# Reordered statistics, sums and tail in a fused cross-attention and mixture-of-experts kernel

## What was changed

Seven edits. The statistics of context groups 2 and 3 are taken in pieces of four or five tiles between the chunks, and the checks of the score range move one or two chunks later. TensorE runs filler products (`keep_busy`, results unused) before the first scores and in the tail. The wide-range branch becomes a loop over query tiles instead of eight copies. In the loop the sums of a run two steps behind instead of one, so that only the step of the swap moves them, and the remainder is summed at step 20 of each pair. The stored heads are projected before the last sums. The tail goes in two halves of four tiles: last heads added, statistics, scales and transposes for each half, with the experts of the first half begun before the second half is ready; the norms zf and the start of acc move to GpSimd; the softmax of two is a tanh. The dummy first `down` is gone, and the first two pairs of expert halves are unrolled.

```diff
...
+        LAST_AT = [[0, 1, 2, 3], [4, 5, 7, 2]]
+        TURN_AT = [3, 5]
...
+            for c in range(QC):
+                pool.wait_ge(late_scaled, c + 1)
+                for k in range(4 * c, 4 * c + 4):
+                    ins = pool.tensor_scalar(tiles(zf)[:, k, :], tiles(x1)[:, k, :], neg_mean[:, k:k + 1], rstd[:, k:k + 1],
+                                             ALU.add, ALU.mult)
+                ins.then_inc(zf_ready, 1)
+                pool.wait_ge(zf_ready, c + 1)
+                n = slice(c * BANK, (c + 1) * BANK)
+                pool.tensor_tensor(acc[:, n], x1[:, n], zf[:, n], ALU.add).then_inc(acc_ready, 1)
...
-            deviations(4, 2 * STAT_T, STAT_T, eps_ln, 1.0)
             for i in range(3, CHUNKS):
                 affine(i)
+                if i == 4:
+                    deviations(4, 2 * STAT_T, STAT_T, eps_ln, 1.0)
+                if i == 7:
+                    deviations(5, 3 * STAT_T, STAT_T, eps_ln, 1.0)
                 second_part(i - 2)
                 evacuate(i - 1)
-                if i == 4:
-                    deviations(5, 3 * STAT_T, STAT_T, eps_ln, 1.0)
...
+            act.preload_act_table(ACT.Sqrt)
+            def late_deviations(c):
+                s = slice(4 * c, 4 * c + 4)
+                act.wait_ge(var_ready, 6 + c)
+                nc.scalar.activation(sd[:, s], tmp[:, 0, s], ACT.Sqrt, bias=eps_ln, scale=1.0 / DIM).then_inc(sd_ready, 1)
+                nc.scalar.activation(sd[:, QT + 4 * c:QT + 4 * c + 4], tmp[:, 0, s], ACT.Sqrt, bias=eps_late,
+                                     scale=(1.0 + EPS_RMS) / DIM).then_inc(sd_ready, 1)
+            def take_turned(c):
                 act.wait_ge(xs_turned, c + 1)
-                nc.scalar.activation(xnT[:, c * BANK:(c + 1) * BANK], banks[:, 2 + c, :], ACT.Copy, scale=C("ns"))\
+                nc.scalar.activation(xnT[:, c * BANK:(c + 1) * BANK], banks[:, TURN_AT[c], :], ACT.Copy, scale=C("ns"))\
                   .then_inc(xn_ready, 1)
-            act.wait_ge(top_ready, 1)
-            nc.scalar.activation(wt2[:, :, 1], wt2[:, :, 0], ACT.Exp).then_inc(ratio_ready, 1)
-            act.preload_act_table(ACT.Silu)
-            with act.Fori(0, 2 * EXPERTS) as r:
+            def silu(r):
                 for u in range(2):
                     act.wait_ge(up_gate_ready, 2 * r + u + 1)
                     nc.scalar.activation(sg[:, u, :], banks[:, 2 * u + 1, :], ACT.Silu).then_inc(silu_ready, 1)
+            late_deviations(0)
+            take_turned(0)
+            late_deviations(1)
+            act.preload_act_table(ACT.Silu)
+            silu(0)
+            take_turned(1)
+            silu(1)
+            act.wait_ge(top_ready, 1)
+            nc.scalar.activation(wt2[:, :, 1], wt2[:, :, 0], ACT.Tanh, scale=0.5).then_inc(ratio_ready, 1)
+            with act.Fori(2, 2 * EXPERTS) as r:
+                silu(r)
...
+            def key_tiles(g, lo, hi):
+                dve.wait_ge(ctx_loaded[g], 16)
+                for t in range(g * STAT_T + lo, g * STAT_T + hi):
+                    ins = nc.vector.bn_stats(st6[:, t, :], ctx_in[:, t, :])
+                if hi == STAT_T:
+                    chain(ins)
+                    moments(g * STAT_T, STAT_T)
...
             split_chunk(0)
-            key_stats(2)
-            key_scales(2)
+            key_tiles(2, 0, 5)
             third_part(0)
             split_chunk(1)
             dve.wait_ge(gram_ready, 1)
             nc.vector.tensor_tensor(gram[:].rearrange("p (h d) -> p h d", d=HEAD),
                                     banks[:, 6, 0:DIM].rearrange("p (h d) -> p h d", d=HEAD),
                                     block.unsqueeze(2).to_broadcast([P, HEADS, HEAD]), ALU.mult).then_inc(gram_set, 1)
+            key_tiles(2, 5, 9)
             third_part(1)
             split_chunk(2)
+            key_tiles(2, 9, STAT_T)
+            third_part(2)
+            split_chunk(3)
+            key_scales(2)
...
+            key_tiles(3, 0, 5)
             third_part(3)
             split_chunk(4)
+            key_tiles(3, 5, 9)
+            third_part(4)
+            split_chunk(5)
+            key_tiles(3, 9, STAT_T)
+            third_part(5)
+            split_chunk(6)
+            key_scales(3)
...
-            take_sums(PAIRS - 1)
-            nc.vector.memset(hT[1], 0.0).then_inc(h_ready, 2)
...
+            take_sums(PAIRS - 1)
...
+            def add_last(c, hh, t):
+                u, k = QC * hh + c, 4 * c + t
+                if hh == 0:
+                    dve.wait_ge(last_projected, k + 1)
+                else:
+                    dve.wait_ge(last_added, k + 1)
+                ins = nc.vector.scalar_tensor_tensor(
+                    tiles(x1)[:, k, :], banks[:, LAST_AT[c][t], hh * DIM:(hh + 1) * DIM], r_last[:, t, u:u + 1],
+                    tiles(x1)[:, k, :], ALU.mult, ALU.add)
+                return ins.then_inc(last_added if hh == 0 else last_whole, 1)
+            def late_scales(c):
+                s = slice(4 * c, 4 * c + 4)
+                dve.wait_ge(sd_ready, 7 + 2 * c)
+                nc.vector.reciprocal(rstd[:, 0:2 * QT].rearrange("p (a t) -> p a t", a=2)[:, :, s],
+                                     sd[:, 0:2 * QT].rearrange("p (a t) -> p a t", a=2)[:, :, s]).then_inc(late_scaled, 1)
+                dve.wait_ge(late_scaled, c + 1)
+                for k in range(4 * c, 4 * c + 4):
+                    ins = nc.vector.tensor_scalar(tiles(xs)[:, k, :], tiles(x1)[:, k, :], neg_mean[:, k:k + 1],
+                                                  rstd[:, QT + k:QT + k + 1], ALU.add, ALU.mult)
+                ins.then_inc(xs_ready, 1)
+            add_last(0, 0, 0)
+            for t in range(1, 4):
+                add_last(0, 0, t)
+                add_last(0, 1, t - 1)
+            add_last(0, 1, 3)
+            dve.wait_ge(last_whole, 4)
+            stats(tiles(x1), 0, 4)
+            for t in range(4):
+                add_last(1, 0, t)
+            late_scales(0)
+            for t in range(4):
+                add_last(1, 1, t)
+            dve.wait_ge(last_whole, QT)
+            stats(tiles(x1)[:, 4:, :], 4, 4)
+            late_scales(1)
+            def hidden(r, u, half):
+                dve.wait_ge(up_ready, 2 * r + u + 1)
+                dve.wait_ge(silu_ready, 2 * r + u + 1)
+                nc.vector.tensor_tensor(hT[half][:, u, :], banks[:, 2 * u, :], sg[:, u, :], ALU.mult)\
+                  .then_inc(h_ready, 1)
+            for r in range(2):
+                for u in range(2):
+                    hidden(r, u, r)
...
+            add_expert(0, 0, 0)
+            for r in range(2, 4):
+                for u in range(2):
+                    hidden(r, u, r % 2)
+                add_expert(r - 1, 1 - r % 2, (r - 1) // 2)
+            with dve.Fori(2, EXPERTS) as e:
                 for half in range(2):
                     hidden(2 * e + half, 0, half)
                     hidden(2 * e + half, 1, half)
-                    add_expert(2 * e + half, 1 - half, e + half)
+                    add_expert(2 * e + half - 1, 1 - half, e + half - 1)
             nc.vector.memset(small[0:1, 8:9], 0.0).then_inc(acc_done, 1)
-            add_expert(2 * EXPERTS, 1, EXPERTS).then_inc(acc_done, 1)
+            add_expert(2 * EXPERTS - 1, 1, EXPERTS - 1).then_inc(acc_done, 1)
...
+            def keep_busy(n):
+                for _ in range(n):
+                    nc.tensor.matmul(banks[:, 6, :], W(W_Q), wts[:, 0:BANK], start=True, stop=True)
...
+            keep_busy(3)
             pe.wait_ge(v_taken, CHUNKS)
...
                     pe.wait_ge(max_loaded, 16 * 9 * (h + 1))
-                    for t in range(QT):
+                    nc.tensor.matmul(banks[:, 6, 0:1], W(W_Q), ident[:, 0:1], start=True, stop=True)
+                    with pe.Fori(0, QT) as t:
                         for lot in range(3):
                             pe.wait_ge(max_taken, 3 * (QT * h + t) + lot + 1)
+                            nc.tensor.matmul(banks[:, 6, 0:1], W(W_Q), ident[:, 0:1], start=True, stop=True)
                             for k in range(lot * 6 * BANK, min((lot + 1) * 6 * BANK, KEYS), BANK):
                                 w = min(BANK, KEYS - k)
-                                ins = nc.tensor.matmul(banks[:, k // BANK % 6, 0:w], q_head[0:ROWS, t * P:(t + 1) * P],
+                                ins = nc.tensor.matmul(banks[:, k // BANK % 6, 0:w], q_head[0:ROWS, bass.ds(t * P, P)],
                                                        kaug[0:ROWS, 1, k:k + w], start=True, stop=True)
...
+            def project_stored():
+                pe.wait_ge(attn_ready, QC)
...
-                new_pair = s if 0 < u < PAIRS else None
-                if new_pair == 2:
+                swap = s == 2 and 0 < u < PAIRS
+                if swap:
                     sums_b(g - 3)
-                    sums_rest(u - 1)
-                elif new_pair != 1 and 1 <= g <= ALL_STEPS:
```

(151 more changed lines are left out.)

41 lines of the change are left out of this document (8 added, 33 removed).

## What the kernel has to compute

```python
def attn(query, context, mask):                 # query is _layernorm(x)
    qn = _layernorm(query, qn_w, qn_b); cn = _layernorm(context, cn_w, cn_b)
    q, k, v = (_split_heads(a @ W.T + b) for ...)
    logits = where(mask, -inf, einsum('bhqd,bhkd->bhqk', q * SCALE, k))
    return merge(einsum('bhqk,bhkd->bhqd', softmax(logits), v)) @ Wo.T + bo
def ffn(x):                                     # x is _layernorm(x)
    xn = rms_norm(x, norm_scale)
    weights, ids = top 2 of softmax over xn @ w_router.T
    u, gate = split(xn @ w_up[id].T)
    return x + sum(weights * ((u * silu(gate)) @ w_down[id].T))
x = x + attn(_layernorm(x), ctx, mask)
return x + ffn(_layernorm(x))
```

## Where the time went without the edit

| what | value |
|---|---|
| median of three runs | 880.46 us (877.79 to 881.29) |
| the profiled execution: time, span | 879.85 us, 878.1 us |
| TensorE busy / VectorE / ScalarE | 800.3 / 769.5 / 720.6 us |
| opening, until the first score | 67.68 us |
| loop, until the last exponential of ScalarE ends | about 761 us |
| first expert product | 787.17 us |
| granted clock from 60 to 80 us, from 780 to 800 us | 0.58, 0.74 |
| TensorE / VectorE / ScalarE busy from 150 to 400 us | 236.9 / 239.5 / 238.6 us of 250 |

### One profiled run, no edit

One profiled execution on the slowest core, in us unless ns is written; L12 is line 12 of the kernel. 1 busy time (PEld: TensorE's weight loads), 2 busy tenths in 40 slices (PEclk: granted clock), 3 DMA queues, 4 the chain that ended last, 5 costly groups with the idle time before them and its releaser, 6 DMA issues.

```text
span 878.1 us, 13919 instructions
## 1 busy us (share of the span) xinstructions
PE 800.3 (91%) x5549; PEld 205.0 (23%) x5549; DVE 769.5 (88%) x1570; ACT 720.6 (82%) x537; POOL 34.4 (4%) x61
## 2 busy tenths in 40 slices
PE   3877999999999999999999999999999999869998
PEld 2551111111111111111111111111111111246665
DVE  6856989999999999999999999999999999875444
ACT  2677999899989999999999989998999899622221
POOL 5640000000000000000000000000000000000000
PEclk9996999999999999999999999999999999969999
DMA  7562300100010001000100010001000001000000
GB/s 203 139 205 81 114 21 1 60 2 1 1 60 1 1 1 61 1 1 7 55 1 1 17 45 1 2 21 40 3 1 1 4 13 32 1 0 25 24 24 24
DMA packets 23147, 28.48 MB, mean 32 GB/s; under 512 B 4570, under 2 KB 18686, under 8 KB 22282
## 3 DMA queue, kind: packets, MB, share of 16 engines
q1 hardware_dynamic: 23086, 27.63, 10.7%
HBM read 20.04 MB, written 6.91 MB: 31 GB/s over the span
## 4 chain that ended last, share of the span: by engine, by line
DVE 52%; ACT 22%; PE 21%; DMA 3%; issue 2%; SPq 1%; DVEq 0%
DVE ctx_in L841 24%; ACT probs L615 12%; DVE ctx_in L824 9%; ACT probs L610 7%; DVE probs L846 6%; PE banks L1099 5%; PE banks L1129 4%; DVE ctx_in L830 4%; PE banks L1256 3%; DVE ctx_in L835 3%; PE banks L1248 3%; PE banks L1250 3%; ACT probs L606 2%; DVE probs L882 2%; DMA kparts_dram<-probs 1%
## 5 line engine op out<-in xcount | busy, mean ns | idle before, releaser
L1129 PE MATMUL banks<-probs,v_all 128*9 128x512 f32 x3200 | 418.4, 597 | 5.1 <-DVE ctx_in L870 3.3
L610 ACT ACTIVATE probs<-banks 128x2048 f32<-128x2048 f32 x200 | 374.9, 1875 | 4.3 <-PE banks L1099 4.3
L841 DVE SCALAR_TENSOR_TENSOR ctx_in<-ctx_in 128x512 f32<-128x512 f32 x501 | 343.6, 686 | 4.6
L615 ACT ACTIVATE probs<-banks 128x1536 f32<-128x1536 f32 x200 | 290.5, 1453 | 33.2 <-PE banks L1099 25.4
L1099 PE MATMUL banks<-qaug,kaug 52*128 52x512 bf16 x1600 | 274.3, 388 | 42.3 <-ACT probs L615 12.4
L1099 PEld LDWEIGHTS banks<-qaug,kaug 52*128 52x128 bf16 x1600 | 61.5, 94 | 447.1 <-ACT probs L615 184.5
L824 DVE TENSOR_SCALAR ctx_in<-banks 128x512 int32<-128x512 f32 x167 | 114.8, 687 | 31.6 <-PE banks L1099 31.3
L846 DVE SCALAR_TENSOR_TENSOR probs<-ctx_in 128x512 f32<-128x512 f32 x167 | 114.2, 684 | 0.0
L1129 PEld LDWEIGHTS banks<-probs,v_all 128*9 128x9 f32 x3200 | 48.5, 88 | 140.3 <-issue 121.4
L830 DVE TENSOR_SCALAR ctx_in<-ctx_in 128x512 int32<-128x512 int32 x167 | 70.1, 420 | 0.0
L835 DVE TENSOR_SCALAR ctx_in<-ctx_in 128x512 int32<-128x512 int32 x167 | 70.1, 420 | 0.0
(11 more groups left out here) (135 smaller groups left out, 258.4 us busy)
## 6 DMA issues: line engine op xcount, KB each, us to landing
kparts_dram<-probs SPq DMA_DIRECT2D x12, 384.0 KB, 10.7
kaug<-kparts_dram SPq DMA_DIRECT2D x14, 300.2 KB
ctx_in<-ctx SPq DMA_DIRECT2D x4, 832.0 KB, 9.4
kaug<-kparts_dram SPq DMA_DIRECT2D x14, 200.1 KB
nT<-w_up SPq DMA_DIRECT2D x8, 256.0 KB, 2.6
qaug<-qparts_dram SPq DMA_DIRECT2D x12, 128.0 KB
kaug<-kparts_dram SPq DMA_DIRECT2D x14, 100.1 KB
wdown<-w_down SPq DMA_DIRECT2D x1, 1024.0 KB, 7.7
```

Source lines behind the costliest of these rows:

```text
L610: nc.scalar.activation(probs_a[g % 4].rearrange("p (b n) -> p b n", n=BANK), banks[:, 0:4, :], ACT.Exp, scale=EXP_SCALE).then_inc(a_done, 1)
L615: nc.scalar.activation(probs_b[g % 4][:, 0:3 * BANK].rearrange("p (b n) -> p b n", n=BANK), banks[:, 4:7, :], ACT.Exp, scale=EXP_SCALE).th ...
L841: nc.vector.scalar_tensor_tensor(poly[k % 2], frac[k % 2] if first else poly[k % 2], EXP_D[d], frac[k % 2], ALU.add, ALU.mult).then_inc(vc ...
L1129: return nc.tensor.matmul(banks[32 * unit:32 * unit + VW, 7, :], v_all[:, tile, 2 * u + unit // QC, :], unit_probs, start=first, stop=Fals ...
```

## A guess before measuring

A different thing paces each part: key reload and low clock in the opening, three engines about 95% busy in the loop, a serial chain in the tail. Gains 5 + 9 + 11 = 25 us give 855 us, range 845 to 867.

## On the chip

New time over old: 0.9916, so faster.

The changed kernel takes 872.13 us (median; 871.21 to 874.08), the kernel before measured beside it 880.01 us (877.79 to 881.29). The ratio is 0.9916, 95% interval 0.9889 to 0.9943: faster by 7.9 us, where 25 were forecast. The profiled execution took 871.77 us, with a span of 869.6.

What follows compares the result with a forecast made beforehand.

Steps and rivals of the forecast that it cites:

- the halved tail: Tail, last exponential to first expert product: halving the serial chain starts the experts about 11 us sooner; 11 us counted.
- the loop: Steps at head-pair changes: the new order skips no sums, so 8 to 10 us of ScalarE's 16 us waits come back.
- the two waits of ScalarE: Loop, each of seven head-pair changes: 1.02 and 1.27 us waiting for scores, from sums skipped and done later; 16 us.
- this microsecond of products: Loop, step 20: the remainder's 1 us of products must fit into that step.
- The opening: Up to the first steps: shorter TensorE gap, clock perhaps held, keys stored sooner; 5 us counted.
- The statistics in pieces: Opening: they free VectorE between chunks, so the keys should be stored 2 to 3 us sooner.
- The fillers: Opening, before first scores: they cut TensorE's 6.6 us gap to about 4; if that holds the clock, some 3 us return.
- The way to slower: Loop: TensorE has 0.1 us slack per step; 200 steps each 0.2 us longer cost 40 us, giving about 904 us.

## Afterwards

### Why the direction was right and the size wrong

**The whole gain is the tail's, and the forecast had that part right.** Eleven microseconds were forecast for the halved tail and 10.8 measured: the stretch from the last step's exponential to the end fell from 118.53 to 107.74 us. With the new tail on the old opening and the old loop the kernel took 870.93 us against 881.0, 10.1 less, no less than the whole change brought (7.9). The mechanism was the one forecast: experts that begin about 11 us sooner, with small terms either way behind them. The first expert product starts 17.8 us after the last exponential instead of 27.6, so 9.8 sooner; the rest behind it is 1.0 us shorter; and the clock between 780 and 800 us is 1.00 (2.4 GHz) where it was 0.74. The tail's edits were not tried one by one, so how much the halving brings and how much the fillers in it is not shown.

**The failed step that cost most is the loop: 9 us forecast, 0.4 measured.** The forecast took the two waits of ScalarE at the first change of head pair (1.02 and 1.27 us) for all seven changes, 16 us, and put them down to one step's sums, which are skipped and done a step later with the remainder's products beside them. The new order skips none, so most of the 16 us were to go, with the remainder's products moved to step 20 of each pair. (Over all seven changes the two steps were about 13 us longer than steady ones, by their times of 29.34 and 30.95 us.) The move of the remainder is what failed.

- Step 2 of a pair fell by 5.83 us over the seven changes, but the products now stand in step 20, where the three engines are about 95% busy, and there they lengthen all eight pairs, by 6.20 us in sum. The forecast named this microsecond of products and gave it no price of its own.
- Step 3 was to gain from the sums no longer skipped, and kept its time (30.95 us before, 30.32 after). TensorE has to wait there for VectorE to copy the finished sums out of bank 7, which the forecast had no term for. With the remainder's products gone from ahead of this wait, TensorE only waits longer: 7.5 us over the seven changes instead of 3.3.

With the products put back at the change, and the new order of the other sums kept, the loop took 668.22 us instead of 672.96, and the waits for the copy were 3.3 us again. Step 2 then took 28.89 us, nearly as before, so its wait came almost wholly from the remainder's products and not from the skipped sums. Step 3 took 25.17 us, so there the skipped sums were indeed a cause. The new order of sums is thus worth about 5 us in the loop (668.22 against 673.33), and the remainder's new place took them back.

What is left of the second wait has more than one cause. With the copy at the front of VectorE's step, TensorE's wait for it vanished, and it waited 0.68 us for VectorE's next instruction instead; the loop gained 1.55 us. With the copy cut from 512 columns to 8 at five changes as well, those steps became 0.4 us shorter again. Step 3 of the changed kernel takes about 1 us more than a steady step: some 0.3 us of it is the copy's place, 0.4 its length, and the rest is not split further.

**The opening: 5 us forecast, a loss of 2.7 in the trace.** In the four traces with exactly this opening the fifth step's exponential starts at 86.1 to 89.4 us, in the two with the old one at 86.2 and 86.5: the loss is between nothing and 3 us, and the gain did not come. Two steps failed.

- The statistics in pieces were to have the keys stored 2 to 3 us sooner. VectorE did finish chunk 3 4.5 us sooner (35.9 against 40.4 us), but the stores of chunks 2 and 3 left at 40.0 us in both, because SyncE's queue is served in order and had the queries' transfers ahead of them; in the trace of the changed kernel it issued nothing from 35.6 to 37.6 us, and then their loads. The Trainium skill (DMA: Bandwidth & Descriptors, section "Anatomy of one DMA — SWDGE (gpsimd) path") says that DMA engines don't wait on semaphores and that such a wait is done by the sequencer that issues; the trace agrees for SyncE's queue, though the section is on another path. With the old order of the statistics put back the changed kernel took 869.36 us (0.9869 of before, against 0.9916): the pieces bring nothing. That the loads leave about a microsecond later with the new order is seen in five traces against three; why stays open.
- The fillers were to cut the gap to about 4 us and hold the clock. The gap was 5.28 us, as the keys came later, and the clock fell to 0.50 (1.2 GHz). With only VectorE's copy moved in the loop, a run had the gap at 2.14 us, and the clock fell all the same, within the first step, in which TensorE was busy 1.48 of 5 us. The Trainium skill (TensorE: Matmul & The Clock Gate, section "What's actually happening") says that the gate follows how busy the engine has been of late; the trace agrees. With two more fillers ahead and six within the first two steps, the clock was back at 0.91 from 75 to 80 us, and the first steps took 16.35 us against 16.28. There the fillers took time themselves, one of them 2.07 us, so this does not tell what the clock alone costs.

The forecast also missed that the loop's new order touches the opening. Sums that run two steps behind leave the loop's first two steps without any, and the clock came back later: from 80 to 85 us it was 0.50, where it was 0.97 before. The first five steps took 16.3 to 18.0 us in five traces with the new order, one of them with the old statistics, and 15.6 in two with the old order. No run changes this alone, so it is likely and not shown.

**The way to slower did not come about.** Steady steps would have had to grow by 0.2 us. The loop's steps other than those named take 586.2 us in sum before and 586.1 after.

In sum, 25 us were forecast from 5, 9 and 11; the trace has +2.7, -0.4 and -10.8, which makes -8.5.

### What to carry to other kernels

In a loop whose engines are all nearly full, work moved to a quiet-looking step costs most of its length there, each time (here about 0.8 of 1.04 us, eight times); the cheap place is right ahead of a wait that is there anyway. So list for each wait what it waits for, and ask what ends it once the first cause is gone: here TensorE went on waiting for a copy of 0.7 us, and longer than before, as the work that had covered the wait was gone. Data that are ready sooner bring nothing as long as the queue that issues their transfer is held by an earlier entry, so look at the queue's own timeline first.

### What the runs showed of the hardware

- The clock fell behind an idle time of only 2.14 us, at work as thin as 1.48 us busy of 5; filling part of the idle time did not hold it.
- Fillers run when the clock is already low are dear: one took 2.07 us at 0.50, and about 0.9 at full clock (three in 2.74 us).
- The arrival of the stored and reloaded keys differs between executions of the same opening by about as much as the change was to win there: the first scores, which wait for them, start anywhere from 67.2 to 69.7 us in four traces.
